# Adding the second FFN bias on VectorE, one product per down block, in place of one GpSimd loop

**Profile.** How to read it: one execution, slowest core, us unless ns; L and a number is a source line. 1 busy time by engine, 2 the same in 40 slices (tenths; PEclk the granted TensorE clock), 3 DMA queues, 4 the chain that set the end, 5 groups by cost and what they waited for, 6 DMA issues and landing times.

```text
span 809.6 us, 10485 instructions
## 1 busy us (share of the span) xinstructions
PE 734.3 (91%) x3513; PEld 356.1 (44%) x3513; DVE 412.7 (51%) x649; ACT 296.3 (37%) x459; POOL 170.0 (21%) x147
## 2 busy tenths in 40 slices
PE   3345469879999999999999999999999999999998
PEld 2335454334444444444444444444444444444443
DVE  6999968876355324542455235522552255223222
ACT  4556664342224322332234222422242224222220
POOL 2689940989840000000000000000000000000000
PEclk9565769989999999999999999999999999999999
DMA  9200005102000200030003000300030000000112
GB/s 323 96 2 0 1 1 182 52 3 101 1 1 4 101 0 1 0 104 0 0 0 104 0 0 0 104 0 0 0 104 0 0 0 1 0 1 7 47 52 104
DMA packets 17095, 30.27 MB, mean 37 GB/s; under 512 B 800, under 2 KB 2984, under 8 KB 17072
## 3 DMA queue, kind: packets, MB, share of 16 engines
q1 hardware_dynamic: 16896, 29.89, 10.6%
q10 hardware_dynamic: 176, 0.09, 0.0%
HBM read 25.78 MB, written 4.19 MB: 37 GB/s over the span
## 4 chain that ended last, share of the span: by engine, by line
PE 78%; DVE 8%; POOL 6%; issue 3%; DMA 2%; ACT 1%; SPq 0%; DVEq 0%; POOLq 0%
PE ps L1134 13%; PE ps L1136 13%; PE ps L1135 13%; PE ps L1093 12%; PE ps L1092 12%; PE ps L1091 12%; POOL arena_s L434 3%; DVE arena_v L955 2%; POOL arena_t L419 2%; POOL arena_y L428 1%; DMA xa<-in_x_dram 1%; DVE arena_t L675 1%; DVE arena_t L683 1%; POOL arena_y L440 1%; DVE bn L643 1%
## 5 line engine op out<-in xcount | busy, mean ns | idle before, releaser
L612 ACT ACTIVATE arena_t<-ps,bias,gsc 128x512 f32<-128x512 f32 x128 | 99.0, 774 | 339.0 <-PE ps L1093 339.0
L955 DVE SCALAR_TENSOR_TENSOR arena_v<-arena_t,scale,arena_v 128x512 f16<-128x512 f32 x128 | 108.3, 855 | 196.4 <-ACT arena_v L616 196.4
L1134 PE MATMUL ps<-arena_y,arena_v 128*128 128x512 f16 x512 | 195.0, 381 | 9.8 <-DVE xa L972 8.1
L1135 PE MATMUL ps<-arena_y,arena_v 128*128 128x512 f16 x512 | 194.8, 381 | 0.0
L1136 PE MATMUL ps<-arena_y,arena_v 128*128 128x512 f16 x512 | 194.8, 380 | 0.0
L1093 PE MATMUL ps<-xh,arena_y 128*128 (+1 forms) x496 | 188.0, 379 | 0.0
L1092 PE MATMUL ps<-xl,arena_y 128*128 (+1 forms) x496 | 188.0, 379 | 0.0
L1091 PE MATMUL ps<-xh,arena_y 128*128 (+1 forms) x496 | 188.0, 379 | 0.0
L972 DVE SCALAR_TENSOR_TENSOR xa<-ps,rwd,xa 128x512 f32<-128x512 f32 x128 | 95.1, 749 | 164.7 <-PE ps L1136 163.6
L616 ACT ACTIVATE arena_v<-arena_t,scale 128x512 f16<-128x512 f32 x128 | 92.4, 722 | 7.5 <-DVE scale L841 1.3
L1134 PEld LDWEIGHTS ps<-arena_y,arena_v 128*128 128x128 f16 (+1 forms) x512 | 50.2, 98 | 71.9 <-DVE xa L972 6.9
(11 more groups left out here) (131 smaller groups left out, 541.7 us busy)
## 6 DMA issues: line engine op xcount, KB each, us to landing
stage<-in_L_ffn_w_dram SPq DMA_DIRECT2D x15, 1024.0 KB, 5.2
arena_v<-in_ctx_dram SPq DMA_DIRECT2D x4, 1024.0 KB, 13.9
out_dram<-xa SPq DMA_DIRECT2D x16, 256.0 KB, 2.0
xa<-in_x_dram SPq DMA_DIRECT2D x3, 1024.0 KB, 11.9
xa<-in_x_dram SPq DMA_DIRECT2D x4, 256.0 KB, 3.6
stage<-in_L_ffn_w_dram SPq DMA_DIRECT2D x4, 256.0 KB, 3.6
arena_t<-in_L_ffn_b_dram SPq DMA_DIRECT2D x2, 256.0 KB, 7.0
b1rows<-in_L_ffn_b_dram ACTq DMA_DIRECT2D x1, 64.0 KB
```

The lines of the kernel that those rows point to most:

```text
L612: nc.scalar.activation(g32[:, f, :], psA[f], ACT.Gelu_apprx_tanh, scale=gsc[:, par, f:f + 1], bias=bias[:, par, f:f + 1]).then_inc(g_ready, 1)
L955: nc.vector.scalar_tensor_tensor(hl[:, bass.ds(n, 1), f, :].rearrange("p a t -> p (a t)"), g32[:, f, :], scale[:, par, HID:HID + 1], hh[:, ...
L1134: nc.tensor.matmul(psB[t], hid_h, w2h[:, par, f, :], start=(f == 0), stop=False)
L1135: nc.tensor.matmul(psB[t], hid_h, w2l[:, par, f, :], start=False, stop=False)
```

**Old kernel.**

| what | value |
|---|---|
| time, median of 3 runs | 811.68 us (811.15 to 811.73) |
| span of the profiled execution | 809.6 us |
| TensorE busy | 734.3 us, 91% |
| VectorE busy | 412.7 us, 51% |
| ScalarE busy | 296.3 us, 37% |
| GpSimd busy | 170.0 us, 21% |
| L955, VectorE, low part of the hidden units | 128 times, 108.3 us, mean 855 ns |
| L972, VectorE, down tile added to `xa` | 128 times, 95.1 us, mean 749 ns |
| L474, GpSimd, bias row times router weight | 32 times, 36.6 us, mean 1165 ns |
| chain that ended last, by engine | PE 78%, DVE 8%, POOL 6%, issue 3%, DMA 2%, ACT 1% |

**Reference program.**

```python
x = x + wkv(time_decay, time_first, layernorm(x), ctx)
h_in = layernorm(x).reshape(2048, 512)
logits = h_in @ gate_w.T
_, sel = top_k(logits.sum(axis=0), 2)            # the same two experts for all tokens
rw = softmax(logits[:, sel], axis=1)             # 2048 x 2 router weights
h = gelu(einsum('nd,kdf->knf', h_in, w1[sel]) + b1[sel])
y = einsum('knf,kfd->knd', h, w2[sel]) + b2[sel]   # b2: one row of 512 for each expert
x = x + einsum('nk,knd->nd', rw, y)
```

**Patch.** The GpSimd loop with its buffer `bt` and its semaphore goes. VectorE does, ahead of the additions of each down block, one instruction of 128x512: a bias row times a router weight, added to one tile of `xa`. Chunk `c`, block `n` does expert `n % 2` of tile `2c + n // 2`, so that all 32 products (16 tiles, 2 experts) are done by the end of the last chunk. A wait ahead of it and a wait behind it order it against the additions of L972 on the same engine.

```diff
-            pool.wait_ge(rw_ready, TOPK)
-            pool.wait_ge(d_b2, 16 * TOPK)
-            with pool.Fori(0, TILES) as t:
-                for k in range(TOPK):
-                    nc.gpsimd.tensor_tensor(bt[:, k, :], b2b[:, k, :], rw[:, k, bass.ds(t, 1)].broadcast_to([P, C]),
-                                            ALU.mult).then_inc(b2_step, 1)
-                pool.wait_ge(b2_step, t * 3 + 2)
-                nc.gpsimd.tensor_tensor(bt[:, 0, :], bt[:, 0, :], bt[:, 1, :], ALU.add).then_inc(b2_step, 1)
-                pool.wait_ge(b2_step, t * 3 + 3)
-                xt = xa[:, bass.ds(t, 1), :].rearrange("p a c -> p (a c)")
-                nc.gpsimd.tensor_tensor(xt, xt, bt[:, 0, :], ALU.add).then_inc(b2_done, 1)
-                pool.wait_ge(b2_done, t + 1)
...
+            def add_b2(c, n):
+
+                k, near = n % TOPK, n // TOPK
+                if n == 0:
+                    dve.wait_ge(d_b2, 16 * TOPK)
+                xt = xa[:, bass.ds(c * 2 + near, 1), :].rearrange("p a c -> p (a c)")
+                dve.wait_ge(acc_done, (c + 1) * TILES + n * GB)
+                dve.wait_ge(b2_done, c * NB + n)
+                nc.vector.scalar_tensor_tensor(xt, b2b[:, k, :], rw[:, k, bass.ds(c * 2 + near, 1)], xt,
+                                               ALU.mult, ALU.add).then_inc(b2_done, 1)
+
             def down(c, par, n):
...
                     dve.wait_ge(rwd_ready, c + 1)
+                add_b2(c, n)
                 for t in range(GB):
                     tile = n * GB + t
                     dve.wait_ge(down_mm, (c + 1) * TILES + tile + 1)
-                    dve.wait_ge(b2_done, tile + 1)
+                    dve.wait_ge(b2_done, c * NB + n + 1)
                     dve.wait_ge(acc_done, c * TILES + tile + 1)
```

More of the change, by code:

```diff
@@ L77, in wkv_moe_kernel @@
     HID, W2, NS = FT, FT + 1, FT + 2
+    assert NB == 2 * TOPK and NCH * NB == TILES * TOPK
     assert NB == 4 and FT == 4 and CT == 4 and GB == 4 and C == 512 and NCH % 2 == 0
@@ L186, in wkv_moe_kernel @@
         b2b = arena_t[:, TU:TU + TOPK * C].rearrange("p (k c) -> p k c", k=TOPK)
-        bt = arena_t[:, TU + TOPK * C:TU + 2 * TOPK * C].rearrange("p (k c) -> p k c", k=TOPK)
         ps = ctx.enter_context(nc.psum_tensor("ps", [P, 8, 512], F32))
@@ L281, in wkv_moe_kernel @@
         down_mm = sem("down_mm")
-        b2_step = sem("b2_step")
         b2_done = sem("b2_done")
```

**After the run.** Faster: a run takes 1.3% less time than it did.

The changed kernel takes 800.53 us (median of 4 runs, 800.25 to 801.34) against 811.7 us before: a ratio of 0.9865, 95% interval 0.9851 to 0.9879. That is 11.2 us faster.

A forecast was written before the change was run, and what follows sets the result against it. TensorE was taken to bound the feed-forward stage, with 12.1 us lost to idles and clock. 12.1 - 1.5 - 3.3 = 7.3 us gained, so 804.4 us, range 801.5 to 807.5 us.

The forecast's parts named there:

- VectorE is late because its own instructions are slow beside GpSimd: Chunk 0: four L955 take 6.28 us beside the loop; without it VectorE reaches the first down block some 6 us earlier.
- TensorE's idles in chunk 0 shrink: TensorE waiting for VectorE beside the GpSimd loop: idles of 1.70 and 1.69 us go, 6.43 us shrinks to about 1.5 us.
- The clock does not fall any more: Behind the 6.43 us idle: about ten matmuls no longer run at 0.43 instead of 0.22 us, some 2.3 us.
- The new instruction stalls the first down block of chunks 1 to 6: There one microsecond more turns 0.5 us slack into a stall of 0.5 to 0.6 us: 3.3 us given back.
- The strongest way to the other side: New stalls in six chunks and the first drop the clock: 20.9 us against 12.1 us, 820.5 us; chance of slower 0.06.

**Why the forecast had the direction right and the size wrong.**

The main cause of the 11.2 us: the GpSimd loop made VectorE's instructions with two SBUF inputs longer during chunk 0 (1.57 us instead of 0.75 us for the low part of the hidden units, 3.17 us instead of 2.35 us for a 128x2048 split of weights). TensorE stood idle behind them three times, 9.82 us in all, and behind the longest idle its matmuls stood 0.43 us apart instead of 0.22 us. With the loop put back beside the changed kernel, writing to a scratch buffer for which nothing waits, the same instructions took 1.57 us again and the kernel 816.8 us. So it is the work of GpSimd itself, and not the waiting for its result, that cost the time. The trace of before says the same: between 139 and 192 us no wait of VectorE is put down to GpSimd.

The Trainium skill, GPSIMD Engine Reference, section Specifications, says that GpSimd's interfaces to SBUF are shared with VectorE, and that VectorE's instructions with two SBUF inputs or in a two-port mode contend for them. This case's trace agrees for the two-input ones: 0.75 to 1.57 us, while an addition with one input in PSUM stayed at 0.74 us and a reduction with one input at 2.27 us. The setting of the router weights (128x16, a single SBUF tensor input) was slowed too, from 0.29 to 1.27 us, so two SBUF inputs are not the whole of it; whether it ran in a two-port mode, no row shows.

Point by point:

- **VectorE is late because its own instructions are slow beside GpSimd: right.** Four low parts took 6.28 us before and 2.74 us after. The 0.75 us for one of them with the loop over does not stand in the rows named for it, which show additions of the same length; it is the row at 247.55 us below. VectorE was forecast to reach the first down block some 6 us earlier; it set its router weights at 155.95 us instead of 163.56 us, 7.6 us earlier, 0.5 us of it already ahead of chunk 0.
- **TensorE's idles in chunk 0 shrink: right.** Forecast were 1.70 and 1.69 us gone and 6.43 us down to about 1.5 us. Measured is a single idle of 1.12 us where the three added up to 9.82 us: 8.7 us.
- **The clock does not fall any more: right.** Before, the twelve matmuls behind the long idle took from 166.58 to 171.26 us, 4.68 us; after, from 158.89 to 161.49 us, 2.60 us. That is 2.1 us, forecast as 2.3 us (ten matmuls at 0.43 instead of 0.22 us make 2.1 us). The granted clock went from 0.70 to 1.00 there.
- **The new instruction stalls the first down block of chunks 1 to 6: the mechanism was right, the size was the step that failed.** Forecast were 0.5 to 0.6 us in each of six chunks, 3.3 us. Measured: the matmul that needs the bank comes about 0.2 us late in chunks 2 and 4 (325.16 us, with the one ahead of it at 324.74 us and 0.216 us between matmuls), about 0.01 us late in chunks 1, 3 and 5, and not late in chunk 6: some 0.5 us in all. Leaving out the bias altogether made the kernel 1.0 to 1.4 us faster, chunk 0 included, where 1.0 us of it lies by the two traces. This term alone is 2.8 us too large.
- **Why it was too large:** the slack and the price of the instruction were both read at one place, chunk 1: 0.5 us of slack beside 0.97 us for the instruction and its wait. But ahead of VectorE's small instruction between the reduction and the first additions (the square of the maximum) stood 0.48 us of idle in chunk 1, 0.24 us in chunks 3 and 5 and none in chunks 2 and 4, and in the changed kernel this idle is gone. The instruction and its wait took 0.84 us there (239.62 to 240.46 us), and the square came 0.34 us sooner behind the start of the reduction. From the start of the last low part to the end of the second addition chunk 1 took 5.48 us before (247.55 to 253.03) and 5.96 us after (235.91 to 241.87): 0.48 us more, not 0.97 us. TensorE wants that bank 6.0 us behind the same start (253.55 us before), so the slack was just used up. In chunk 2, without that idle, the same stretch grew by about 0.9 us, from a slack of 0.8 us. Why the small instruction waited in some chunks before, no run shows.
- **That there is no slack left in that block, and plenty in the others, was tested.** One more product of the same size in the first down block of each chunk gave 805.4 us, seven waits of TensorE with 4.6 us in all; one more in each of the other three blocks gave 801.0 us, against 800.5 us without either.
- **The strongest way to the other side, a fall of the clock behind each new stall, did not come:** the idles that were left are at most 1.12 us, and the granted clock stays at 1.00 from 140 us to the end.

These are the rows of chunk 1 before: the last low part, the reduction, the square behind its idle, and the matmul that wants the bank.

```profile
247.55 0.75 DVE L955 SCALAR_TENSOR_TENSOR arena_v<-arena_t,scale,arena_v 128x512 f16<-128x512 f32 x1 [1.84 <-ACT arena_v L616]
248.22 2.28 DVE L932 TENSOR_REDUCE mx<-stage 128x2048 f32 x1
250.97 0.16 DVE L935 SCALAR_TENSOR_TENSOR q<-mx  x1 [0.48 <-DVE mx L932]
...
253.55 0.38 PE L1134 MATMUL ps<-arena_y,arena_v 128*128 128x512 f16 x1
```

The same rows after, and below them the late matmul of chunk 2 with the one ahead of it:

```profile
235.91 0.75 DVE L941 SCALAR_TENSOR_TENSOR arena_v<-arena_t,scale,arena_v 128x512 f16<-128x512 f32 x1 [1.84 <-ACT arena_v L602]
236.58 2.28 DVE L918 TENSOR_REDUCE mx<-stage 128x2048 f32 x1
238.99 0.16 DVE L921 SCALAR_TENSOR_TENSOR q<-mx  x1
...
241.93 0.39 PE L1132 MATMUL ps<-arena_y,arena_v 128*128 128x512 f16 x1
...
324.74 0.38 PE L1134 MATMUL ps<-arena_y,arena_v 128*128 128x512 f16 x1
325.16 0.39 PE L1132 MATMUL ps<-arena_y,arena_v 128*128 128x512 f16 x1
```

The sum with the measured terms: 8.7 + 2.1 - 0.5 = 10.3 us. Another 0.5 us of the difference of the two traces (11.1 us) lies ahead of chunk 0, where VectorE reached it at 139.90 instead of 140.41 us, mostly because the first weights landed earlier (125.44 and 125.96 us). The runs of one kernel differ by as much, so it is not put down to the change. The last 0.3 us come from how an idle is counted: a row counts it from the modelled end of the matmul ahead, 0.38 us behind its start, while matmuls follow each other 0.216 us apart. So every idle cost 0.16 us more than its row says, three times before and once after; compared matmul by matmul the three idles of before cost 9.0 us more than the one of after. The trace thus gained 3.8 us more than the forecast of 7.3 us: 2.8 us by the mis-sized stalls, 0.5 us by the idles and the clock in chunk 0, and 0.5 us that are not of the change.

**What to carry to other kernels.**

An engine that looks free can be dear: before work is given to GpSimd, look at what VectorE runs meanwhile, and compare the mean of the same instruction with and without GpSimd busy, kind by kind. Here 82.7 us of GpSimd work, for which nothing was seen to wait, became 24 us of VectorE work, and the kernel got faster by 11 us: VectorE's other work in chunk 0 became shorter, and TensorE waits for the new work only at one place in each chunk. To price an instruction that is added to a partly idle engine, read the slack at the place where the bottleneck waits for it, in several rounds of the loop and not one, and take out idle time that belongs to that round alone.

**What the runs showed of the hardware.**

- A 128x16 instruction with a single SBUF tensor input (the setting of `rwd`) took 1.27 us beside the GpSimd loop and 0.29 us without it, and one 128x6 instruction (the scales) 1.25 us against 0.17 us: larger factors than for any of the long instructions. Not every small one was slowed: the two on either side of the scales, also 128x6, took 0.15 and 0.16 us beside the loop. What sets them apart, no run shows.
- TensorE's granted clock stayed at 1.00 behind idles of 1.1 and 1.7 us. Behind 3.44 us, in the changed kernel with the GpSimd loop into a scratch buffer beside it, it was 0.70 in that stretch of 10 us, and the matmuls behind the idle stood 0.43 us apart instead of 0.22 us, as behind 6.43 and 7.26 us. So the idle that grew from 1.69 to 3.44 us cost about 2.8 us more than its own length (twelve matmuls in 5.09 us instead of 2.60 us, and a few slow ones behind them).
- The same fall of the clock did not cost the same each time: 2.1 us behind the idle of 6.43 us, 2.8 us behind those of 7.26 and 3.44 us.
